# Attention after a mixture of experts: row gathers issued earlier, the combine moved to the end of its step

## The diff under test

The gathers of a batch are issued in two halves of 8: the second half at the old place (body b issues it for batch b + 1), the first half two batches ahead, at the end of GpSimd's body; before the first body GpSimd issues the first half of batch 1 too. On VectorE `combine` goes from behind `low_p` to the end of its step. The statistics of batch b + 1 on VectorE and its norm on ScalarE each go one step later.

```diff
--- before.py
+++ after.py
@@ -1242,9 +1242,9 @@
                                        bv[:].unsqueeze(1).to_broadcast([P, HALF, D]),
                                        ALU.add).then_inc(xr_biased[h], 1)
 
-                def gather_y(b):
-
-                    for g in range(b * PICKS, (b + 1) * PICKS):
+                def gather_y(b, half):
+
+                    for g in range(b * PICKS + half * NYB, b * PICKS + (half + 1) * NYB):
                         j, k = (g - b * PICKS) // 4 * 2 + g % 2, g // 2 % TOPK
                         after(pool, combined, (g - NYB) // (2 * TOPK) + 1)
                         at = b * PICKS + k * TPC + j
@@ -1257,7 +1257,7 @@
                     if routed(b):
                         r.pool_scale(pool, b - 1)
                     if b < end:
-                        gather_y(b + 1)
+                        gather_y(b + 1, 1)
                     bias(b, 1)
                     if b is not end:
                         scale(b + 1)
@@ -1267,8 +1267,12 @@
                     if routed(b):
                         r.pool_gates(pool, b - 1)
                         r.pool_onehots(pool, b - 1)
-
-                gather_y(0)
+                    if b < end - 1:
+                        gather_y(b + 2, 0)
+
+                gather_y(0, 0)
+                gather_y(0, 1)
+                gather_y(1, 0)
                 scale(0)
                 pool.wait_ge(w_in, 16 * 3)
                 bias(0, 0)
@@ -1473,8 +1477,8 @@
                             r.act_turn(act, b - 1, [i - 1])
                         if routed(b) and i == 5:
                             r.act_exp(act, b - 1)
-                        if i in (4, 5) and b < end:
-                            norm(b + 1, range((i - 4) * HALF, (i - 3) * HALF))
+                        if i in (5, 6) and b < end:
+                            norm(b + 1, range((i - 5) * HALF, (i - 4) * HALF))
                         if i + 2 < TPC:
                             exp(b, i + 2)
                         if i in XT_STEPS and b < end:
@@ -1594,8 +1598,6 @@
                             r.dve_onehots(dve, b - 2, range(2 + 2 * u, 4 + 2 * u))
                     for i in range(TPC):
                         low_p(b, i)
-                        if i < TPC // 2 and b < end:
-                            combine(b + 1, i)
                         if routed(b) and i == 5:
                             r.dve_largest(dve, b - 1)
                         if i + 2 < TPC:
@@ -1604,9 +1606,9 @@
                             r.dve_list(dve, b - 2)
                         if i > 0:
                             residual(b, i - 1)
-                        if i in (2, 3) and b < end:
-                            norm_stats(b + 1, range((i - 2) * HALF, (i - 1) * HALF))
-                            if i == 3:
+                        if i in (3, 4) and b < end:
+                            norm_stats(b + 1, range((i - 3) * HALF, (i - 2) * HALF))
+                            if i == 4:
                                 norm_mean_var(b + 1)
                         if routed(b) and b < end and i == 7:
                             r.dve_choose(dve, b - 1)
@@ -1614,6 +1616,8 @@
                             low_x(b + 1, xt_units(i))
                         if i > 1:
                             route_stats(b, i - 2)
+                        if i < TPC // 2 and b < end:
+                            combine(b + 1, i)
                     if b is not end:
                         low_qk(b + 1, range(0, 4))
                         if routed(b):
```

## What the kernel has to compute

```python
x = x + 0.5 * ffn(layernorm(x))
x = x + attn(layernorm(x))
x = x + 0.5 * ffn(layernorm(x))

def attn(x):                       # one head, 256 wide
    q, k, v = split(x @ W_qkv.T + b_qkv)
    return softmax(causal(q @ k.T) / 16) @ v

def ffn(x):                        # 16 experts, top 2, capacity 1.25 * T * 2 / 16
    probs = sigmoid(x @ gate_w.T)
    top_vals, sel = top_k(probs, 2)
    weights = top_vals / (top_vals.sum(-1) + 1e-6)
    # token t's k-th choice takes the next free slot of expert sel[t, k]
    out_slot = gelu(padded @ w1) @ w2
    return (out_slot[slot] * weights).sum(over k)
```

## Where the time went without the edit

| | before |
|---|---|
| time, median of 3 | 1794.48 us (1792.89 to 1795.76) |
| profiled execution, its own time | 1790.88 us |
| its span | 1789.2 us |
| granted TensorE clock, mean | 0.947 |
| PE busy | 1514.2 us (85%) |
| DVE busy | 1148.5 us (64%) |
| ACT busy | 693.7 us (39%) |
| POOL busy | 930.6 us (52%) |
| gathers of `y1` rows (L1251), POOL | 128 in 124.5 us, 973 ns each, first at 615.5, last at 1086.1 us |

### One profiled run, no edit

One profiled execution on the slowest core, in us unless ns is written; L12 is line 12 of the kernel. 1 busy time (PEld: TensorE's weight loads), 2 busy tenths in 40 slices (PEclk: granted clock), 3 DMA queues, 4 the chain that ended last, 5 costly groups with the idle time before them and its releaser, 6 DMA issues. The chain is left out here.

```text
span 1789.2 us, 33072 instructions
## 1 busy us (share of the span) xinstructions
PE 1514.2 (85%) x11100; PEld 1416.5 (79%) x11101; DVE 1148.5 (64%) x3084; ACT 693.7 (39%) x1348; POOL 930.6 (52%) x923
## 2 busy tenths in 40 slices
PE   5995999999999658898898898958997988788883
PEld 4763999999999647787787787858987977787883
DVE  4997666676676447677877877776654554545441
ACT  3340443443444234445445345423343333333331
POOL 2344633343343143533643634237777787777776
PEclk9999999999999879999999999978999988989996
DMA  4421634444443333434324323115656555655544
GB/s 164 151 94 42 191 117 135 119 156 133 121 152 112 108 120 95 143 89 126 121 88 125 119 84 106 62 39 129 126 98 122 99 99 99 122 99 102 96 77 57
DMA packets 161858, 198.49 MB, mean 111 GB/s; under 512 B 22752, under 2 KB 138976, under 8 KB 161760
## 3 DMA queue, kind: packets, MB, share of 16 engines
q0 software_dynamic: 44544, 81.04, 22.8%
q1 hardware_dynamic: 117216, 116.16, 20.1%
HBM read 119.69 MB, written 77.46 MB: 110 GB/s over the span
## 5 line engine op out<-in xcount | busy, mean ns | idle before, releaser
L803 POOL DMA_INDIRECT m_xg<-rows,m_gidx x320 | 336.7, 1052 | 286.6 <-ACT m_yo L988 193.7
L938 PE MATMUL psum<-m_w2h,m_hh 128*128 128x256 f32 x1092 | 311.0, 285 | 0.2
L938 PE MATMUL psum<-m_w2l,m_hh 128*128 128x256 f32 x1092 | 309.0, 283 | 0.0
L938 PE MATMUL psum<-m_w2h,m_hl 128*128 128x256 f32 x1092 | 308.8, 283 | 0.0
L814 POOL DMA_INDIRECT out<-m_yo,m_sidx x160 | 268.6, 1679 | 58.5 <-issue 41.8
L1011 DVE TENSOR_TENSOR m_xl<-psum,m_xh 128x512 fp32r<-128x512 f32 x160 | 110.4, 690 | 269.5 <-ACT m_xh L970 269.3
L978 ACT ACTIVATE m_h<-psum 128x512 f32<-128x512 f32 x320 | 189.1, 599 | 227.9 <-PE psum L911 224.4
L911 PE MATMUL psum<-m_xh,m_w1h 128*128 128x256 f32 (+1 forms) x1112 | 245.9, 304 | 0.0
L911 PE MATMUL psum<-m_xl,m_w1h 128*128 128x256 f32 (+1 forms) x1112 | 234.0, 294 | 0.0
L911 PE MATMUL psum<-m_xh,m_w1l 128*128 128x256 f32 (+1 forms) x1112 | 232.5, 292 | 0.0
L1023 DVE TENSOR_TENSOR m_hl<-m_h,m_hh 128x512 fp32r<-128x512 f32 x320 | 223.4, 698 | 11.0
(11 more groups left out here) (218 smaller groups left out, 3106.8 us busy)
## 6 DMA issues: line engine op xcount, KB each, us to landing
y<-m_yo SPq DMA_DIRECT2D x80, 256.0 KB, 2.2
raw<-w SPq DMA_DIRECT2D x32, 512.0 KB, 5.0
m_raw<-w SPq DMA_DIRECT2D x32, 512.0 KB, 4.7
r_xc<-x SPq DMA_DIRECT2D x16, 512.0 KB, 4.2
rows<-r_xn SPq DMA_DIRECT2D x8, 1024.0 KB, 7.1
at_xa<-x SPq DMA_DIRECT2D x16, 512.0 KB, 4.8
x<-at_xa SPq DMA_DIRECT2D x16, 512.0 KB, 3.1
at_xr<-x SPq DMA_DIRECT2D x16, 512.0 KB, 4.9
```

The source lines that it names most:

```text
L803: pool.indirect_dma_start(xg[b][:, t, :], None, rows[:, :], bass.IndirectOffsetOnAxis(gidx[j // GPE][:, k:k + 1], axis=0),).then_inc(gathe ...
L938: last = pe.matmul(out, a[p][:, f, t * P:(t + 1) * P], b[w][:, f, :], start=(n == 0), stop=(n == 3 * FC - 1))
```

## Timing with the edit

New time over old: 0.9773, so faster.

The kernel after takes 1752.64 us (median of 4 runs, 1751.48 to 1757.1) beside 1794.17 us before (the 1794.48 us of the table above with one more run): a ratio of 0.9773, 95% interval 0.9753 to 0.9792. The profiled execution of after took 1751.85 us, its span is 1750.1 us.

The account below looks back on a forecast made before the run. The prediction took TensorE to set attention's pace, stopping for a late VectorE. Its terms, -24 + 4 + 5 + 2, gave about -13 us: 1782 us, range 1768 to 1796.

Parts of the forecast that it names:

- The waits for the residual: Attention, TensorE waiting on VectorE behind the combine: most of 27.8 us goes, about 3.5 us in each of seven batches, 24 us.
- The late norm: ScalarE in attention: its wait for the factors moves one step with norm and statistics and is mostly kept, costing 2 us.
- The late router factors: Eight gathers on GpSimd delay the router's norm factors; ScalarE's exponential comes 0.6 us later, 4 us over six batches.
- The rival of the prediction: Late router factors hold ScalarE some 3 us longer in six batches, giving back 18 us, near 1799 us; slower: 0.15.
- The start: Before the first batch four more gathers precede its factors on GpSimd, costing about 5 us while TensorE is empty.

## Afterwards

### Why the prediction was wrong in size and right in direction

The prediction summed -24 us for waits of TensorE for the residual, +4 us for router factors that come late behind eight gathers, +5 us for the gathers added ahead of the first batch and +2 us for the norm one step later, 1782 us in all with 1768 as the lower bound. Measured were 1752.64 us, 41 us less than before where 13 were forecast.

**The main cause.** VectorE, which works strictly in order, did three things ahead of work that TensorE waits for: it waited for gathered rows, it did the combine, and it stood behind a ScalarE that waited for norm factors. With all three out of the way TensorE's idle time over the seven batches, counted from the first batch's first exponential to the last batch's, fell from 55.1 to 21.3 us. That is 33.8 of the 44.1 us by which this stretch became shorter; the remaining 10.4 us are shorter busy time of its matmuls. No one part carries it. With the late norm alone the kernel is 8 us faster than before, with the early gathers alone 12 us, with the combine last and the late norm but the old gathers 26 us, and with the early gathers and the late norm but the combine at its old place 20 us, each beside before on its own chip; all three give 41 us. In TensorE's idle time the early gathers are worth 7.9 us alone and 16.6 us on top of the other two: rows that are late hold up VectorE wherever the combine stands. In the length of the stretch itself they are worth the same both times, 17.4 and 17.2 us; the two measures differ by the busy time of the matmuls, spoken of below. In that length the parts nearly add: 17.4 us for the early gathers, 10.4 for the late norm and 16.6 for the last place on top of the late norm make 44.4, and 44.1 were measured. Without the last place they do not: early gathers and late norm together gave 22.9 us, not 27.8. A combine that stands in front costs 2.0 to 3.2 us a batch even in the later batches, where VectorE waits at most 1.6 us for rows, and 7.3 us in the one batch where it waits 3.05 us for them. The Trainium skill, "PSUM — Partial Sum Buffer", section "Engine vs sequencer instructions", says that the queues of ScalarE, VectorE and GpSimd are strictly first in, first out. The traces agree: with the combine last and the gathers at their old place, VectorE waited 3.11 us for rows, began the next tile's low part only behind the combine, and TensorE stood 3.44 us for it.

**The waits for the residual, priced at 24 us: the mechanism was right, the size nearly.** They went from 27.8 to 0.6 us. It is the combine's place that takes them away: with the combine still in front they were 24.0 us with the early gathers alone, 24.4 us with the late norm alone and 19.6 us with both. The prediction left 4 us of them standing, and counted no other wait of TensorE. TensorE's other waits fell by 6.7 us in all: the wait ahead of the router's transposes from 13.9 to 10.6 us, that for an exponential from 4.0 us to none, the low part's about even (7.4 and 8.1 us).

**The late norm, priced as a cost of 2 us: wrong in sign, and the step that failed in the reasoning.** The prediction said that ScalarE's wait for the factors moves one step and is mostly kept. It is kept (2.05 us a batch against 2.20), but its length was the wrong thing to look at. What counts is what stands behind it: at the old place the exponential of tile 6 did, which started 2.9 us after its row maximum had ended, and VectorE idled 3.5 us for it. A step later the exponential of tile 7 stands behind it, and its row maximum ends only when the norm does (897.16 and 897.31 us in one batch). The late norm alone took 8 us off the kernel and 8.6 us off TensorE's idle time, where a cost of 2 us was put down.

**The late router factors, priced at 0.6 us in each of six batches: not shown to cost more, the size open.** The gathers put them 7.8 us behind the batch's first exponential (8.2 forecast), and ScalarE waited 4.7 us for them. The exponential behind them came 0.1 to 0.2 us later than before in four of five batches, and 1.5 us sooner in the fifth. TensorE does wait for them, 10.6 us in five waits, where before it waited 13.9 us at the same place for another result; with the combine last and the late norm but the old gathers this wait is absent, and that exponential comes 4.0 us sooner. But putting them back on time won little: with the factors on time and the rows still early the kernel took 1751.35 us, a ratio of 0.9758 against 0.9773, some 3 us less with an interval from 2 us more to 8 us less, so the 4 us of the prediction cannot be told from nothing. Most of the time that ScalarE wins there is lost to the second half of the gathers, which waits for free buffers. The rival of the prediction, 18 us lost to these factors, did not come.

**The start, priced at 5 us: right.** The first exponential came 6.6 us later than before, 5.5 us of it not from the phase ahead; with the second batch's early gathers issued behind the first batch's norm factors it came 5.2 us sooner.

**What was not in the sum at all: busy time of matmuls, 10.4 us.** 7.8 us of it lie in the first three batches, whose mean granted clock went from 0.95 to 0.97 up to 1.00. That goes with the idle time only loosely. With the early gathers alone, TensorE idled 47.2 us and still had 1.00 in six of seven batches; after, it idled 21.3 us and had 0.97 in four. It is not the chance of one execution either: the kernel that differs from after only in the order at the start has 399.5 us beside 399.1, with 1.00 in the same three batches and 0.97 in the same four. Outside the seven batches, where the change does little, the matmuls were busy 5.8 us less too, of 1104.8. So how much of the 10.4 us belongs to the change, and by what path, stays open.

In short, by the spans the kernel gained 39.1 us where 13 were forecast. Of the 26 us between them, 10.4 are busy time of matmuls that the sum did not have, 6.7 are other waits of TensorE that it did not count, 3.2 are waits for the residual beyond the 24 us, and 6 are the charges for late factors and late norm: what these two did to TensorE stands already in its waits, all of which are counted here. Start and rest of the span together came as forecast (6.6 less 1.6 against 5), and 0.2 us is rounding and the difference between the rows of waits and the idle time. This sum says where the time lay, not which edit took it: the run with the late norm alone puts about 10 of the 26 us (8 gained where 2 were charged) on the step that had its sign wrong.

### What to carry to other kernels

On an engine that works in order, read a wait by what stands behind it, not by its length: moving a norm with its wait of 2 us from ahead of one exponential to ahead of the next gained 8 us here. When work for the next batch is threaded into the steps of this one, it belongs behind everything that the busiest engine waits for, and its data have to be there by then: last place and the norm's move without early data gained 26 us, early data alone 12 us, all three 41 us. When an engine's waits are summed for a forecast, take all rows of the bottleneck engine's view, here 55 us, of which 21 stayed, and not only the row that the change names.

### What the runs showed of the hardware

Indirect gathers on GpSimd kept their price when their place changed: before and after, 0.95 us busy (median of 128, single ones up to 1.5 us) with mostly 0.30 us ahead of each, 1.25 us apiece in a row, and 2.8 us (median) from issue to landing. The eight that moved ahead of the router's factors took GpSimd 10.1 us (785.2 to 795.3 us in the third batch).

The granted clock can fall after a short stop within a batch. Busy time by stretch of the kernel after, in batch 4, counted from 0 (start and end, duration, then busy us and instructions of PE, PEld, DVE, ACT, POOL; granted clock, DMA share, GB/s):

```profile
912.17:918.17 6.00, 6.00 (x52) 5.46 (x52) 5.84 (x22) 2.28 (x7) 4.62 (x7) 1.00 0.60 195
918.17:920.17 2.00, 0.90 (x6) 0.60 (x4) 1.68 (x4) 0.12 (x1) 1.56 (x3) 1.00 0.10 37
920.17:922.17 2.00, 0.98 (x6) 0.97 (x7) 0.17 (x1) 2.00 (x6) 1.43 (x2) 0.81 0.00 0
922.17:924.17 2.00, 2.00 (x7) 1.71 (x6) 1.96 (x6) 2.00 (x6) 1.56 (x2) 0.50 0.50 137
924.17:926.17 2.00, 2.00 (x14) 1.70 (x14) 1.85 (x5) 1.28 (x3) 1.53 (x2) 0.84 0.38 92
```

TensorE stood 2.1 us in the second and third of these stretches; then it ran at 0.50, the lower of its two levels (1.2 GHz), and came back to 1.00 (2.4 GHz) by itself while it was busy. In batch 2 of the same execution the stop was as long, and the granted clock stayed at 1.00 for the rest of the batch. The Trainium skill, "TensorE: Matmul & The Clock Gate", section "What's actually happening", says that the throttled state is the default and that activity releases it; these rows agree, in that the clock rose again in a stretch that was busy throughout. Why a stop of the same length is followed by the lower clock in one batch and not in another, no run here shows.
